# Second layer's expert tiles: scatters into choice buffers and a final sum, against a chain of accumulating scatters into the output

## The chip, the cores and the metric

One Trainium2 chip, one core. The metric is the device time of the kernel in microseconds (us), in fp32 throughout.

## What is computed

Two layers on 8 sequences of 128 tokens, 256 channels each (1024 tokens). Each layer is a mixer and a feed-forward part, both added to x. The change touches only the second layer's feed-forward part, a mixture of 32 experts of which each token takes 4. An expert takes at most 128 tokens (`CAP`), and each token's result is the weighted sum of its experts' results, plus a gated shared expert, plus x itself:

```python
w_topk, sel = jax.lax.top_k(probs, K)                       # K = 4 of E = 32
valid = pos < CAP                                           # CAP = 128
g = jnp.einsum('ech,ehf->ecf', buf, w_gate)
u = jnp.einsum('ech,ehf->ecf', buf, w_up)
y = jnp.einsum('ecf,efh->ech', jax.nn.silu(g) * u, w_down)
out = jnp.zeros((T, Hq), x.dtype).at[tok].add(gath * wv[:, None])
sh = jax.nn.sigmoid(x @ w_shared_gate) * (jax.nn.silu(x @ sw_gate) * (x @ sw_up) @ sw_down)
return inp + (out + sh).reshape(Bq, Sq, Hq)
```

## The kernel before

The kernel is one program of five engines with semaphores written by hand, in stages (blocks) that follow each other: first mixer, first feed-forward part (its 16 experts computed densely), second mixer (a scan along the tokens), second feed-forward part. Between blocks all engines meet.

**The scan stage** (lines 737 to 945). Beside the scan, which runs on VectorE (DVE) and ScalarE (ACT), SyncE (SP) does work ahead for the next stage: line 773 writes zeros from the tile ZR to the DRAM tensor `y_rows1` (4 x 1024 rows of 1 KB) in eight DMAs of 512 KB; behind these it loads the first expert weights, lines 775 and 777. GpSimd (POOL) fills ZR and, at the end of its list, waits for the eight DMAs. ZR is also the scan's operand of zeros.

**The second feed-forward stage** (lines 970 to 1477). Its inputs X, 8 tiles of 128 tokens, stay in SBUF. In order:

- The normalized rows are written to DRAM (`xn_rows1`, line 1015), the router's 4 experts are chosen, and one-hot matmuls make three tables (`tables_out`, lines 1288 to 1295), one column per expert: SRC, the token of each of its 128 slots; WS, the weight; DST, the row of `y_rows1` that the slot's result goes to. DST is (choice k of the token) x 1024 + token. An unused slot gets a row past the end, and the scatter's bounds check leaves it out.
- Beside this TensorE (PE) computes the shared expert in 12 steps, six for each half of the tokens. DVE adds it to X, four tiles at a time (`add_shared`, line 1219); `s_added` counts these eight. The first four stand in step 7, the last four in the expert loop, at j = 1.
- The expert loop, 32 tiles j, one for each expert. POOL gathers 128 rows of `xn_rows1` into XG (line 1054), up to seven tiles ahead. PE transposes them (1418), ACT and DVE split them and the weights into a rounded part and a rest (1140, 1305; 1133, 1300), PE does gate and up (1431), ACT the silu (1117), DVE the product (1313), PE transposes (1440), ACT copies (1123), PE does down (1453), ACT writes the weighted result to Y (1149) and POOL scatters Y (1060).
- Y has four places (RING). ACT writes place j % 4 only when scatter j - 4 has landed. Each place has a semaphore of its own, so up to four scatters are in flight.
- SP loads weights as places come free (lines 1020 and 1026): 704 KB for two experts' gate and up, when the rests of the two experts before them in that place are made (`w_lo`), and 704 KB for four experts' down.
- The final sum. Because the four choices of a token lie in four buffers of `y_rows1`, SP reads buffer k back once the scatters that can write to it have landed (line 1033; the last in four pieces, line 1037). The places used are XN, XNT, CT and XG, which are free by then. DVE adds them to tiles 0 to 5 of X, POOL to tiles 6 and 7 (lines 1350, 1354, 1083, 1085), and SP writes X to the output in four DMAs (line 1044).

The order of POOL's list, which sets when gathers and scatters go out, is the only one around the change that is written out by hand:

```python
for j in range(GR - 1):
    gather(j)
for j in range(NT1):
    if j + GR - 1 < NT1:
        gather(j + GR - 1)
    scatter(j)
```

ACT's list has, in round j of the loop, `result_out(j - 3)` (Y), `hidden_out(j - 2)` (AT), `round_rows(j + 1)` (XGH), `silu_step(j)` and `round_weights(j + 2)` (W1H), in this order.

Of the kernel before, what the change touches and what calls it, by code (L numbers as in the profile page):

```python
# [20 lines left out]
P = 128  # L21
NB = 8
# [23 lines left out]
UNUSED = 8192.0  # L46
# [19 lines left out]
def build(nc, x, ctx_t, toep, d_skip, gate0, wall, decay, first, norm_w,  # L66
          gate1, w1_1, w2_1, swall, out):
    stack = ExitStack()
    with stack:
# [44 lines left out]
        y_dram = nc.dram_tensor("y_rows1", [K1 * NTOK, C], F32, kind="Internal").ap()  # L114
# [625 lines left out]
        zero_rows = sem("zero_rows")  # L740
# [5 lines left out]
        with ExitStack() as sc:  # L746
# [22 lines left out]
            def _(sp):  # L769
                sp.wait_ge(c_zero, 1)  # L770
                z = y_dram.rearrange("(g p r) c -> g p (r c)", p=P, r=4)
                for g in range(8):
                    sp.dma_start(z[g], ZR[:, :]).then_inc(zero_rows, 16)
# [6 lines left out]
            @block.gpsimd  # L780
            def _(gp):
                nc.gpsimd.memset(ZR[:, :], 0.0).then_inc(c_zero, 1)
                nc.gpsimd.tensor_scalar(LIFT[:, :], FIRST[:, :], -1.0, TOP, ALU.mult, ALU.add).then_inc(c_lift, 1)
                nc.gpsimd.memset(STEP[:, :, :, 0:1], HIGH).then_inc(c_pad, 1)
                nc.gpsimd.memset(EE[:, :, :, 0:1], 1.0).then_inc(c_pad, 1)
                gp.wait_ge(zero_rows, 16 * 8)
# [160 lines left out]
        def wait_choice(eng, k):  # L947

            if k < K1 - 2:
                eng.wait_ge(back_first, 16 * (K1 - 2))  # L950
            else:
                eng.wait_ge(back_next, 16)

# [3 lines left out]
        d_counts = sem("d_counts"); d_onehot = sem("d_onehot"); d_table = sem("d_table"); tables_ok = sem("tables_ok")  # L957
# [4 lines left out]
        scattered = [sem(f"scattered{i}") for i in range(RING)]  # L962
        tx = sem("tx"); xgh = sem("xg_hi"); xgl = sem("xg_lo"); gu = sem("gu"); silu = sem("silu")
        hidx = sem("hid_experts"); ta = sem("ta"); at = sem("at"); dn = sem("dn"); yout = sem("yout")
        w_hi = sem("w_hi"); w_lo = sem("w_lo"); stored = sem("stored")
        back_first = sem("back_first"); back_next = sem("back_next")
        back_last = [sem(f"back_last{i}") for i in range(NB // 2)]
        v_summed = sem("v_summed"); p_summed = sem("p_summed")
        NS = 2 * NSC
        DT = 6  # L970

        with ExitStack() as sr:
            def rb(name, shape, dt=F32):
# [23 lines left out]
            back = [XN[:, :, :]] + [t[:, :, :, :].rearrange("p k b t -> p (k b t)").rearrange(  # L997
                "p (i c) -> p i c", i=NB) for t in (XNT, CT)] + [XG[:, :, :]]
# [14 lines left out]
            def _(sp):  # L1013
# [9 lines left out]
                for g in range(WR // 2, E1 // 2):  # L1023
                    sp.wait_ge(w_lo, 2 * g - WR + 2)
# [4 lines left out]
                yv = y_dram.rearrange("(k i p) c -> k p i c", k=K1, p=P)  # L1029
                for k in range(K1 - 1):  # L1030
                    for r in range(RING):
                        sp.wait_ge(scattered[r], 16 * ((E1 - K1 + k + 1 + RING - 1 - r) // RING))
                    sp.dma_start(back[k], yv[k]).then_inc(back_first if k < K1 - 2 else back_next, 16)
                for r in range(RING):
                    sp.wait_ge(scattered[r], 16 * ((NT1 + RING - 1 - r) // RING))
                for q in (3, 0, 1, 2):
                    sp.dma_start(back[K1 - 1][:, 2 * q:2 * q + 2, :],
                                 yv[K1 - 1][:, 2 * q:2 * q + 2, :]).then_inc(back_last[q], 16)
                for q in range(NB // 2):
                    if 2 * q < DT:  # L1040
                        sp.wait_ge(v_summed, q + 1)
                    else:
                        sp.wait_ge(p_summed, 1)
                    sp.dma_start(out[2 * q:2 * q + 2].rearrange("b p c -> p b c"),
                                 X[:, 2 * q:2 * q + 2, :]).then_inc(stored, 16)
                sp.wait_ge(stored, 16 * (NB // 2))

            @block.gpsimd
            def _(gp):
# [8 lines left out]
                def scatter(j):  # L1058
                    gp.wait_ge(yout, j + 1)
                    nc.gpsimd.indirect_dma_start(  # L1060
                        y_dram, bass.IndirectOffsetOnAxis(ap=DST[:, j:j + 1], axis=0),
                        Y[:, j % RING, :], None, bounds_check=K1 * NTOK - 1,
                        oob_is_err=False).then_inc(scattered[j % RING], 16)
# [9 lines left out]
                for j in range(GR - 1):  # L1073
                    gather(j)
                for j in range(NT1):
# [3 lines left out]

                gp.wait_ge(s_added, NB)  # L1080
                for k in range(K1 - 1):
                    wait_choice(gp, k)
                    p_link(nc.gpsimd.tensor_tensor(X[:, DT:, :], X[:, DT:, :], back[k][:, DT:, :], ALU.add))
                gp.wait_ge(back_last[3], 16)
                nc.gpsimd.tensor_tensor(X[:, DT:, :], X[:, DT:, :], back[K1 - 1][:, DT:, :],
                                        ALU.add).then_inc(p_summed, 1)

            @block.scalar
            def _(act):
# [54 lines left out]
                def result_out(j):  # L1144

                    act.wait_ge(dn, j + 1)
                    if j >= RING:
                        act.wait_ge(scattered[j % RING], 16 * (j // RING))
# [29 lines left out]
            def _(dve):  # L1178
# [109 lines left out]
                def tables_out():  # L1288
                    dve.wait_ge(d_table, K1)
                    v_do(nc.vector.tensor_copy(WS[:, :], tab[:, NT1:]))  # L1290
                    v_link(nc.vector.tensor_scalar(DZ[:, :], tab[:, 0:NT1], 0.0, UNUSED, ALU.is_equal, ALU.mult))
# [3 lines left out]
                    nc.vector.engine_nop().then_inc(tables_ok, 1)  # L1295

# [49 lines left out]

                dve.wait_ge(s_added, NB)
                for k in range(K1 - 1):
# [207 lines left out]
```

## Time and profile before

| | us |
|---|---|
| median of 3 runs | 549.44 (548.09 to 549.79) |
| the profiled execution | 549.48 |
| its span, first to last instruction | 547.6 |
| mean granted clock of TensorE | 0.916 of full speed |
| busy, PE / weight loads / DVE / ACT / POOL | 444.8 / 364.7 / 325.1 / 217.2 / 197.5 |
| expert loop, first result in Y to the last | 433.91 to 523.44 |
| last instruction of the final sum | 543.25 |

Times in the rows are microseconds from the start of the span, unless a column is marked ns. PE is the matmul row of TensorE and PEld its weight loads. A row of a DMA issue on POOL is the time in which POOL makes the transfer's descriptors, 0.95 to 1.7 us, and "landing" is counted from the start of that issue to the transfer's semaphore. SPq, POOLq, DVEq and ACTq are the queues of instructions that only issue, wait or signal. The tensor that the program calls `y_rows1` stands as y_rows in the rows, W1_1 and W2_1 both stand as W (line 1026 loads gate and up, line 1020 down), and the output is out_x.

### The profile page before, as it was taken

Reading aid. Unit: us, or ns where it says so; the run is one execution under the profiler, and the core shown is the slowest. Engines: PE = TensorE matmul, PEld = TensorE weight load, DVE = VectorE, ACT = ScalarE, POOL = GpSimd, SP = SyncE. Lnnn points to the kernel's source line nnn. Section 1 sums busy time; section 2 is a strip of 40 time slices with the busy share of each in tenths; the row PEclk is TensorE's granted clock in tenths of the full one; section 3 lists DMA queues with packets and bytes.
Section 4 is the critical chain, followed back from the end, with each engine's and each line's share of the span. In section 5 each row is a group of like instructions: output and inputs, shape, how many; then the busy total and the mean of one; then the engine's idle time right before and its main releaser. Section 6 shows DMA issues by size and latency. Waiting matters only on the chain. (4 is left out here: it accounts for less than half of the span.)

```text
span 547.6 us, 6784 instructions
## 1 busy us (share of the span) xinstructions
PE 444.8 (81%) x2316; PEld 364.7 (67%) x2316; DVE 325.1 (59%) x588; ACT 217.2 (40%) x401; POOL 197.5 (36%) x173
## 2 busy tenths in 40 slices
PE   0899629989999999999997367189999979787910
PEld 0544328878888888888886323168889868786810
DVE  4799973724544443654535798835894655464516
ACT  1301045423433444454331673154232667575700
POOL 3399621014333333323321000040001676766535
PEclk9999959999999999999999777668999998897975
DMA  8700020074432332422200860020000587886584
GB/s 305 302 1 0 1 58 1 1 185 157 134 123 79 135 110 93 135 95 78 78 0 1 309 210 0 1 77 2 0 1 11 181 267 231 290 259 220 162 260 157
DMA packets 23482, 64.53 MB, mean 118 GB/s; under 512 B 3586, under 2 KB 10891, under 8 KB 22488
## 3 DMA queue, kind: packets, MB, share of 16 engines
q1 hardware_dynamic: 19512, 55.78, 31.7%
q0 software_dynamic: 3072, 8.12, 4.6%
q8 instruction: 19, 0.31, 0.2%
q10 hardware_dynamic: 864, 0.19, 0.2%
q14 instruction: 15, 0.12, 0.1%
HBM read 53.80 MB, written 10.55 MB: 118 GB/s over the span
## 5 line engine op out<-in xcount | busy, mean ns | idle before, releaser
L512 POOL TENSOR_TENSOR SGW<-SGF,CWB 128x512 f32<-128x512 f32 x44 | 60.3, 1370 | 148.5 <-ACT SGF L532 116.9
L687 PE MATMUL PS<-XHI,WHI 128*128 128x512 f32 x200 | 79.0, 395 | 2.0 <-DVE HF L585 1.6
L687 PE MATMUL PS<-XLO,WHI 128*128 128x512 f32 x200 | 78.6, 393 | 0.0
L687 PE MATMUL PS<-XHI,WLO 128*128 128x512 f32 x200 | 78.1, 390 | 0.0
L538 ACT ACTIVATE HHI<-HF 128x512 fp32r<-128x512 f32 x50 | 31.6, 632 | 107.4 <-DVE HF L585 79.0
L585 DVE TENSOR_TENSOR HF<-SGW,PS 128x512 f32<-128x512 f32 x44 | 30.3, 688 | 73.8 <-POOL SGW L512 73.8
L1054 POOL DMA_INDIRECT XG<-xn_rows,SRC x32 | 34.2, 1069 | 66.6 <-DVEq L1295 57.2
L700 PE MATMUL PS<-WHI,HLO 128*128 128x256 f32 x200 | 56.6, 283 | 0.0
L700 PE MATMUL PS<-WLO,HHI 128*128 128x256 f32 x200 | 56.6, 283 | 0.0
L700 PE MATMUL PS<-WHI,HHI 128*128 128x256 f32 x200 | 56.5, 283 | 0.0
L592 DVE TENSOR_TENSOR HLO<-HF,HHI 128x512 fp32r<-128x512 f32 x50 | 34.6, 691 | 28.6 <-ACT HHI L538 27.9
L1060 POOL DMA_INDIRECT y_rows<-Y,DST x32 | 35.0, 1095 | 25.4 <-ACT Y L1149 19.4
L687 PEld LDWEIGHTS PS<-XHI,WHI 128*128 128x128 f32 x200 | 38.0, 190 | 9.2 <-issue 2.6
L687 PEld LDWEIGHTS PS<-XHI,WLO 128*128 128x128 f32 x200 | 37.7, 189 | 8.2
L687 PEld LDWEIGHTS PS<-XLO,WHI 128*128 128x128 f32 x200 | 37.9, 189 | 6.1
L173 PE MATMUL PS<-IDENT,XN 128*128 128x128 f32 x48 | 11.0, 423 | 37.1 <-DVEq L164 27.2
L700 PEld LDWEIGHTS PS<-WHI,HHI 128*128 128x128 f32 x200 | 38.2, 191 | 2.1 <-DVE HLO L592 0.2
L700 PEld LDWEIGHTS PS<-WLO,HHI 128*128 128x128 f32 x200 | 38.2, 191 | 1.8
L700 PEld LDWEIGHTS PS<-WHI,HLO 128*128 128x128 f32 x200 | 38.2, 191 | 0.0
L297 POOL TENSOR_TENSOR KV<-CT 128x1024 f32<-128x1024 f32 x16 | 30.8, 1943 | 16.6 <-PE PS L398 9.1
L1453 PE MATMUL PS<-W,AT 88*128 88x256 f32 x128 | 35.4, 401 | 1.7 <-ACT AT L1123 1.2
L1300 DVE TENSOR_TENSOR W1L<-W,W1H 128x704 fp32r<-128x704 f32 x32 | 28.5, 891 | 12.1 <-ACT W1H L1133 12.1
(224 smaller groups left out, 959.0 us busy)
## 6 DMA issues: line engine op xcount, KB each, us to landing
W<-in_w SPq DMA_DIRECT2D x24, 704.0 KB, 6.1
WRAW<-in_wall SPq DMA_DIRECT2D x25, 384.0 KB, 4.4
CWB<-cw_rows SPq DMA_DIRECT2D x8, 512.0 KB, 3.9
y_rows<-ZR SPq DMA_DIRECT2D x8, 512.0 KB, 5.5
SWRAW<-in_swall SPq DMA_DIRECT2D x1, 2304.0 KB, 10.3
TOEP<-in_toep SPq DMA_DIRECT2D x4, 512.0 KB, 10.5
CWB<-cw_rows SPq DMA_DIRECT2D x4, 448.0 KB, 3.8
CWB<-cw_rows SPq DMA_DIRECT2D x4, 384.0 KB, 3.5
```

The lines of the kernel that those rows point to most:

```text
L173: last = nc.tensor.transpose(PS[:, 4 + n, j * P:(j + 1) * P], XN[:, b, k * P:(k + 1) * P], IDENT[:, :])
L297: nc.gpsimd.tensor_tensor(KV[:, h % KVR, :, :, :], c.rearrange("p n (i o) -> p n i o", o=1).broadcast_to([P, KT * NB, HD, HD]), c.rearrang ...
L512: nc.gpsimd.tensor_tensor(SGW[:, n % 2, :], SGF[:, n % 2, :], CWB[:, y % CWR, h * HT:(h + 1) * HT], ALU.mult).then_inc(f_weighted, 1)
L538: nc.scalar.activation(HHI[:, n % 3, :], HF[:, n % 2, :], ACT.Copy).then_inc(f_hhi, 1)
L585: nc.vector.tensor_tensor(HF[:, n % 2, :], factor[:, n % 2, :], PS[:, b_up + n % 2, :], ALU.mult).then_inc(f_hid, 1)
L592: nc.vector.tensor_tensor(HLO[:, n % 3, :], HF[:, n % 2, :], HHI[:, n % 3, :].bitcast(F32), ALU.subtract).then_inc(f_hlo, 1)
L687: last = nc.tensor.matmul(PS[:, bank, :], w[:, n // 2 % WCH, at:at + P], a[:, k, tokens(n), :].rearrange("p b t -> p (b t)"), start=(m == ...
L700: last = nc.tensor.matmul(out_, a[:, n % 3, t * P:(t + 1) * P], w[:, n // 2 % WCH, KT * 2 * P:], start=(c == 0 and t % 2 == 0 and m == 0), ...
L1054: nc.gpsimd.indirect_dma_start(XG[:, j % GR, :], None, xn_dram, bass.IndirectOffsetOnAxis(ap=SRC[:, j:j + 1], axis=0)).then_inc(gathered[j ...
L1060: nc.gpsimd.indirect_dma_start(y_dram, bass.IndirectOffsetOnAxis(ap=DST[:, j:j + 1], axis=0), Y[:, j % RING, :], None, bounds_check=K1 * N ...
L1300: nc.vector.tensor_tensor(W1L[:, e % WR, :, :], W1_1[:, e % WR, :, :], W1H[:, e % WR, :, :].bitcast(F32), ALU.subtract).then_inc(w_lo, 1)
L1453: last = nc.tensor.matmul(PS[:, b_dn + j % 2, 0:C], AT[:, j % 2, k, :], W2_1[:, j % WR2, k, :], start=(k == 0), stop=(k == 1))
```

## The change

The output in DRAM gets 128 more rows (dump rows), which the host cuts off. X, when the shared expert is in it, is written to the output by SP in two halves; this stands ahead of the first weight load of SP's loop. Each scatter then adds Y to the output's rows in DRAM (`compute_op=ALU.add`). Since two experts can add to the same row, scatter j waits until scatter j - 1 has landed, and scatter 0 until both halves of X have; all scatters share one semaphore. Unused slots of an expert go to the dump rows, one for each slot; DVE makes the new targets with four more instructions behind `tables_ok`. The zero fill of `y_rows1`, its semaphore and POOL's wait for it are gone, and so are the reads of the four buffers, the final additions and the last output write. ACT writes Y's place for tile j when scatter j - 4 has landed, as before.

```diff
...
 TOP = 30.0
-UNUSED = 8192.0
 GR = 8
...
         xn_dram = nc.dram_tensor("xn_rows1", [NTOK, C], F32, kind="Internal").ap()
-        y_dram = nc.dram_tensor("y_rows1", [K1 * NTOK, C], F32, kind="Internal").ap()
         cw_dram = nc.dram_tensor("cw_rows", [E0, NTOK], F32, kind="Internal").ap()
...
         ring_w2 = [sem(f"ring_down{i}") for i in range(WR2 // 4)]
-        zero_rows = sem("zero_rows")
         c_std = sem("c_std"); c_var = sem("c_var"); c_xn = sem("c_xn"); c_tp = sem("c_tp"); c_step = sem("c_step")
...
             def _(sp):
-                sp.wait_ge(c_zero, 1)
-                z = y_dram.rearrange("(g p r) c -> g p (r c)", p=P, r=4)
-                for g in range(8):
-                    sp.dma_start(z[g], ZR[:, :]).then_inc(zero_rows, 16)
                 for g in range(WR // 2):
...
                 nc.gpsimd.memset(EE[:, :, :, 0:1], 1.0).then_inc(c_pad, 1)
-                gp.wait_ge(zero_rows, 16 * 8)
...
-        def wait_choice(eng, k):
-
-            if k < K1 - 2:
-                eng.wait_ge(back_first, 16 * (K1 - 2))
-            else:
-                eng.wait_ge(back_next, 16)
-
         d_var = sem("d_var"); d_std = sem("d_std"); d_ms = sem("d_ms"); d_msr = sem("d_msr"); d_inp = sem("d_inp")
...
         d_logit = sem("d_logit"); d_shifted = sem("d_shifted"); d_exp = sem("d_exp"); d_sel = sem("d_sel")
-        d_counts = sem("d_counts"); d_onehot = sem("d_onehot"); d_table = sem("d_table"); tables_ok = sem("tables_ok")
+        d_counts = sem("d_counts"); d_onehot = sem("d_onehot"); d_table = sem("d_table"); tables_ok = sem("tables_ok"); targets_ok = sem("targets_ok")
         s_gate = sem("s_gate"); s_up = sem("s_up"); s_silu = sem("s_silu"); s_hid = sem("s_hid")
...
         gathered = [sem(f"gathered{i}") for i in range(GR)]
-        scattered = [sem(f"scattered{i}") for i in range(RING)]
+        scattered = sem("scattered")
         tx = sem("tx"); xgh = sem("xg_hi"); xgl = sem("xg_lo"); gu = sem("gu"); silu = sem("silu")
         hidx = sem("hid_experts"); ta = sem("ta"); at = sem("at"); dn = sem("dn"); yout = sem("yout")
-        w_hi = sem("w_hi"); w_lo = sem("w_lo"); stored = sem("stored")
-        back_first = sem("back_first"); back_next = sem("back_next")
-        back_last = [sem(f"back_last{i}") for i in range(NB // 2)]
-        v_summed = sem("v_summed"); p_summed = sem("p_summed")
+        w_hi = sem("w_hi"); w_lo = sem("w_lo"); base_out = sem("base_out")
         NS = 2 * NSC
-        DT = 6
...
-            back = [XN[:, :, :]] + [t[:, :, :, :].rearrange("p k b t -> p (k b t)").rearrange(
-                "p (i c) -> p i c", i=NB) for t in (XNT, CT)] + [XG[:, :, :]]
             block = sr.enter_context(nc.Block())
...
                 for g in range(WR // 2, E1 // 2):
+                    if g == WR // 2:
+                        for h in range(2):
+                            sp.wait_ge(s_added, 4 * h + 4)
+                            sp.dma_start(out[h * HT:(h + 1) * HT, :].rearrange("(i p) c -> p i c", p=P),
+                                         X[:, 4 * h:4 * h + 4, :]).then_inc(base_out, 16)
                     sp.wait_ge(w_lo, 2 * g - WR + 2)
...
                         load_down(g // 2)
-                yv = y_dram.rearrange("(k i p) c -> k p i c", k=K1, p=P)
-                for k in range(K1 - 1):
-                    for r in range(RING):
-                        sp.wait_ge(scattered[r], 16 * ((E1 - K1 + k + 1 + RING - 1 - r) // RING))
-                    sp.dma_start(back[k], yv[k]).then_inc(back_first if k < K1 - 2 else back_next, 16)
-                for r in range(RING):
-                    sp.wait_ge(scattered[r], 16 * ((NT1 + RING - 1 - r) // RING))
-                for q in (3, 0, 1, 2):
-                    sp.dma_start(back[K1 - 1][:, 2 * q:2 * q + 2, :],
-                                 yv[K1 - 1][:, 2 * q:2 * q + 2, :]).then_inc(back_last[q], 16)
-                for q in range(NB // 2):
-                    if 2 * q < DT:
-                        sp.wait_ge(v_summed, q + 1)
-                    else:
-                        sp.wait_ge(p_summed, 1)
-                    sp.dma_start(out[2 * q:2 * q + 2].rearrange("b p c -> p b c"),
-                                 X[:, 2 * q:2 * q + 2, :]).then_inc(stored, 16)
-                sp.wait_ge(stored, 16 * (NB // 2))
+                sp.wait_ge(scattered, 16 * NT1)
...
                     gp.wait_ge(yout, j + 1)
+                    if j == 0:
+                        gp.wait_ge(base_out, 32)
+                    else:
+                        gp.wait_ge(scattered, 16 * j)
                     nc.gpsimd.indirect_dma_start(
-                        y_dram, bass.IndirectOffsetOnAxis(ap=DST[:, j:j + 1], axis=0),
-                        Y[:, j % RING, :], None, bounds_check=K1 * NTOK - 1,
-                        oob_is_err=False).then_inc(scattered[j % RING], 16)
+                        out, bass.IndirectOffsetOnAxis(ap=DST[:, j:j + 1], axis=0),
+                        Y[:, j % RING, :], None, compute_op=ALU.add).then_inc(scattered, 16)
...
                     gather(j)
+                gp.wait_ge(targets_ok, 1)
                 for j in range(NT1):
...
                     scatter(j)
-
-                gp.wait_ge(s_added, NB)
-                for k in range(K1 - 1):
-                    wait_choice(gp, k)
-                    p_link(nc.gpsimd.tensor_tensor(X[:, DT:, :], X[:, DT:, :], back[k][:, DT:, :], ALU.add))
-                gp.wait_ge(back_last[3], 16)
-                nc.gpsimd.tensor_tensor(X[:, DT:, :], X[:, DT:, :], back[K1 - 1][:, DT:, :],
-                                        ALU.add).then_inc(p_summed, 1)
...
                     if j >= RING:
-                        act.wait_ge(scattered[j % RING], 16 * (j // RING))
+                        act.wait_ge(scattered, 16 * (j - RING + 1))
                     nc.scalar.activation(Y[:, j % RING, :], PS[:, b_dn + j % 2, 0:C], ACT.Copy,
...
                     v_do(nc.vector.tensor_copy(WS[:, :], tab[:, NT1:]))
-                    v_link(nc.vector.tensor_scalar(DZ[:, :], tab[:, 0:NT1], 0.0, UNUSED, ALU.is_equal, ALU.mult))
+                    v_link(nc.vector.tensor_scalar(DZ[:, :], tab[:, 0:NT1], 0.0, float(NTOK), ALU.is_equal, ALU.mult))
                     v_link(nc.vector.scalar_tensor_tensor(DF[:, :], tab[:, 0:NT1], -1.0, DZ[:, :], ALU.add, ALU.add))
...
                     nc.vector.engine_nop().then_inc(tables_ok, 1)
+                    v_do(nc.vector.tensor_scalar(DZ[:, :], DZ[:, :], VAL[:, 0, 0:1], 1.0 / NTOK, ALU.mult, ALU.mult))
+                    v_link(nc.vector.tensor_copy(DF[:, :], SRC[:, :]))
+                    v_link(nc.vector.tensor_tensor(DF[:, :], DF[:, :], DZ[:, :], ALU.add))
+                    nc.vector.tensor_copy(DST[:, :], DF[:, :]).then_inc(targets_ok, 1)
...
-                dve.wait_ge(s_added, NB)
-                for k in range(K1 - 1):
-                    wait_choice(dve, k)
-                    v_link(nc.vector.tensor_tensor(X[:, 0:DT, :], X[:, 0:DT, :], back[k][:, 0:DT, :], ALU.add))
-                for q in range(DT // 2):
-                    dve.wait_ge(back_last[q], 16)
-                    pair = slice(2 * q, 2 * q + 2)
-                    nc.vector.tensor_tensor(X[:, pair, :], X[:, pair, :], back[K1 - 1][:, pair, :],
-                                            ALU.add).then_inc(v_summed, 1)
-
             @block.tensor
...
         args.append(nc.dram_tensor(f"in_{name}", v.shape, mybir.dt.from_np(v.dtype), kind="ExternalInput").ap())
-    out = nc.dram_tensor("out_x", (NB, P, C), F32, kind="ExternalOutput").ap()
+    out = nc.dram_tensor("out_x", (NTOK + P, C), F32, kind="ExternalOutput").ap()
     build(nc, *args, out)
     r = run_bass_kernel_spmd(nc, [arrays], core_ids=[0])
-    return r.results[0]["out_x"]
+    return r.results[0]["out_x"][:NTOK].reshape(NB, P, C)
```

## Rows read from the trace of the kernel before

**Rows 1.** The header: span and mean granted clock of the core.

```profile
core 0: 547.6 us, clock 0.916
```

**Rows 2.** Pieces of the chain that ended last: start, length, what.

```profile
347.58 1.28 ACT L1091
...
456.23 0.03 POOLq L1060
456.26 0.74 issue
457.00 8.21 DMA y_rows<-Y,DST
...
520.76 4.90 DMA y_rows<-Y,DST
...
525.72 6.27 DMA XNT<-y_rows
```

**Rows 3.** By stretch: us, PE, PEld, DVE, ACT, POOL busy, PE clock, DMA share, GB/s.

```profile
302.00:316.00 14.00, 5.26 (x32) 5.07 (x32) 9.66 (x24) 9.98 (x15) 1.31 (x4) 0.74 0.87 330
...
436.00:460.00 24.00, 19.94 (x113) 18.26 (x112) 13.18 (x25) 16.10 (x41) 17.64 (x16) 0.93 0.78 252
460.00:485.00 25.00, 21.48 (x122) 19.09 (x120) 13.86 (x26) 17.30 (x44) 18.28 (x17) 0.93 0.85 261
...
512.00:518.00 6.00, 6.00 (x38) 5.38 (x37) 3.76 (x8) 4.80 (x13) 2.84 (x3) 1.00 0.40 121
```

**Rows 4.** The tile y_rows: ns of a scatter's issue, first and last start; landing.

```profile
L1060 POOL DMA_INDIRECT y_rows<-Y,DST x32: 985/1019/1676, 435.2 to 524.7; - x32
...
DMA to landing us min/median/max: 2.4/5.6/9.0
```

**Rows 5.** Timeline of POOL: start, length, line, what, idle before and its releaser.

```profile
508.07 0.98 POOL L1054 DMA_INDIRECT XG<-xn_rows,SRC  x1 [0.30 <-issue]
509.59 1.02 POOL L1060 DMA_INDIRECT y_rows<-Y,DST  x1 [0.55 <-issue]
...
516.38 0.99 POOL L1060 DMA_INDIRECT y_rows<-Y,DST  x1 [1.28 <-ACT Y L1149]
```

**Rows 6.** The gathers' line L1054 (the 32 into XG).

```profile
DMA to landing us min/median/max: 2.7/4.7/9.5
```

**Rows 7.** DMA issues, us to landing: at 516.38, at 524.68, around 424.63, outputs.

```profile
y_rows<-Y,DST POOLq DMA_INDIRECT x1, 3.3
...
y_rows<-Y,DST POOLq DMA_INDIRECT x1, 3.0
...
W<-in_w SPq DMA_DIRECT2D x1, 704.0 KB, 4.2
...
out_x<-X SPq DMA_DIRECT2D x4, 256.0 KB, 2.3
```

**Rows 8.** Timeline of SP: zero fill, two weight loads, the last output writes.

```profile
303.18 7.88 SPq L773 DMA_DIRECT2D y_rows<-ZR  x8
...
424.63 0.35 SPq L1026 DMA_DIRECT2D W<-in_w  x1
...
433.69 0.34 SPq L1026 DMA_DIRECT2D W<-in_w  x1
...
543.28 0.91 SPq L1044 DMA_DIRECT2D out_x<-X  x2
```

**Rows 9.** Timeline of DVE: behind the tables; the last four additions.

```profile
423.11 0.69 DVE L1205 TENSOR_TENSOR HF<-SGF,PS 128x512 f32<-128x512 f32 x1 [1.90 <-PE PS L1395]
...
430.97 1.65 DVE L1219 SCALAR_TENSOR_TENSOR X<-PS,SIG,X 128x256 f32<-128x256 f32 x4
```

**Rows 10.** Timeline of ACT: rounding for expert 4 and Y for tile 0.

```profile
432.59 0.78 ACT L1133 ACTIVATE W1H<-W 128x704 fp32r<-128x704 f32 x1
433.91 0.47 ACT L1149 ACTIVATE Y<-PS,WS 128x256 f32<-128x256 f32 x1 [0.54 <-PE PS L1453]
```

**Rows 11.** The line L1219: ns, first and last start.

```profile
L1219 DVE SCALAR_TENSOR_TENSOR X<-PS,SIG,X x8: 475/476/479, 402.1 to 432.1; 128x256 f32<-128x256 f32 x8
```


## Prediction

> **What bounds the kernel now.** I read the header first: the span is 547.6 us [rows 1]; with the 549.48 us of the profiled execution some 1.9 us lie outside it, and the median of the runs (549.44) is the same to 0.04 us, so the sum can be compared with both. Then the chain that ended last: the last piece of the expert loop on it is a scatter issued at 520.76; from there it runs through the read of a choice buffer, issued at 525.72, into the additions [rows 2]. The last scatter of all, issued at 524.68, lands 3.0 later, at 527.7 [rows 4, 7]; from there to 547.6 nothing but reads, additions and the output write is left, 19.9 us. That is what the change can take away.
>
> Next the expert loop in stretches [rows 3]. Where weights and rows move (436 to 508) the DMA engines are busy 0.78 to 0.85 of the time; where only scatters are left (512 to 518) PE is full and the DMA share is 0.40. Over the whole loop the scatters are issued from 435.2 to 524.7 [rows 4], so the pace is 89.5 / 31 = 2.89 us a tile; undisturbed, four of them from 509.59 to 516.38 are 2.26 us apart [rows 5]. In this kernel up to four scatters may be in flight, and that hides how long each takes.
>
> How long each takes is in the views by tile and of the issues: a scatter lands 5.6 us after its issue in the median (2.4 to 9.0 over all) [rows 4], a gather 4.7 (2.7 to 9.5) [rows 6]. The one issued at 516.38 with no weights moving took 3.3 [rows 7]; the quickest, 2.4, was issued at 518.70, as quiet, and the slowest, 9.0, at 480.95 behind two weight loads. Last, what lies between a wait's release and the POOL instruction: the queue passes its wait at 456.23 in 0.03, and the issue begins 0.74 later [rows 2]. I take 0.77.
>
> **The change part by part.**
>
> *The chain (the decision).* Now scatter j waits until scatter j-1 has landed. A step is then landing plus 0.77 us. With the plain scatter and nothing else moving, landing is 2.4 to 3.3, middle 2.9 [rows 4, 7]: 3.7 us a step, already more than the loop's 2.89. The gather issued between two scatters (0.98 us and 0.30 ahead of it [rows 5]) lies within the flight and costs nothing on this path. What is queued behind the waiting instruction: on POOL gather j+8, which has seven tiles of lead; on ACT, Y's write for tile j+4 waits for scatter j, and behind it stand the next tiles' AT, XGH, silu and W1H, so PE, DVE and the weight loads fall to the chain's pace.
>
> *The addition in DRAM.* The trace has no accumulating DMA. Lower bound: 0, if reading the old row overlaps reading Y. I exclude a gain, since the bytes written are the same and more are read. Upper bound: a whole read of the rows before the write; the quickest gather lands in 2.7 us, of which 0.98 is its issue [rows 5, 6], so 1.7. I take 1.0, a little above the middle, since each row read comes from DRAM as a gather's does. The former scatter skipped unused slots, the new one sends them to dump rows; it is within this term.
>
> *Load on the chain.* As the chain slows the tiles, the same traffic spreads. Traffic of the loaded stretch, share about 0.82 over 72 us, would fill about 22 steps of 5.7 us, 125 us, at share 0.47. Between 2.9 us (share 0.3, the quiet end) and 5.6 (share 0.82) this gives 3.9 us of landing, by a straight line; bounds 3.4 and 5.6. Weight loads stop when PE, some eight tiles ahead of the chain (four tiles of Y, two of PSUM, two of weights), has released the last ring place, so 22 steps are loaded and 10 are quiet.
>
> *The start.* SP must send the base rows before its first weight load of the loop, and the second half waits for `s_added` 8: the last of the four additions ends at 432.6 [rows 9]. Today SP issues the load for experts 4 and 5 at 424.63 and the next at 433.69 [rows 8]. It will be issued at 433.1, behind 512 KB of output, and land at about 439: a 704 KB load takes 4.2 there [rows 7], 512 KB about 1.7 more. ACT rounds expert 4 at 432.59, directly ahead of Y's write for tile 0 at 433.91 [rows 10]; both now wait for 439. Rounding 0.78, Y 0.47, dispatch 0.77: scatter 0 at 441.0 instead of 435.2. The wait on `base_out` has passed by then: issue 432.7 plus about 3.5 for 512 KB (256 KB take 2.3 [rows 7]). The first half goes out at about 404, behind the four additions that begin at 402.1 [rows 11], before any wait for a load or gather: 0, hidden under the shared expert's matmuls, and at most 4 us if it weren't.
>
> *Sum.* Scatter 0 at 441.0; 22 loaded landings of 3.9 + 1.0 make 107.8; 10 quiet ones of 2.9 + 1.0 make 39.0; 31 gaps of 0.77 make 23.9. The last scatter lands at 611.7. From the last output issue at about 543.8 plus 2.3 to the end of the span are 1.5 us today [rows 7, 8]: span 613.2, time 615. So of the 19.9 us behind the last landing 1.5 are left, and that landing comes 84 us later.
>
> *The zero fill.* Eight 512 KB writes of ZR and the POOL wait behind them go. They lie from 303 to about 316 [rows 3, 8], where DVE is busy 9.66 of 14 us and no compute instruction waits for them: 0. The stage lasts until 347.57, where the next one's first table load stands [rows 2], 31 us behind the last of them; without that cover the eight issues are worth 7.88 us. ZR itself stays. The loads of W1_1 and W2_1 behind them on SP only come earlier, for a stage that begins at 347.57.
>
> *Four more DVE instructions* in the tables: about 0.2 each like their neighbours, 0.8 us, in the 1.90 us that DVE idles before 423.11 [rows 9]; without that cover 0.8. POOL's wait for `targets_ok` stands behind seven gathers: 0.
>
> **A page of the skill.** For the landing my rows give 2.4 to 3.3 us quiet. The Trainium skill, "DMA: Bandwidth & Descriptors", section "Anatomy of one DMA — SWDGE (gpsimd) path", puts such a transfer at a fixed 2.0 us plus bytes over 436 GB/s, mostly the write receipt. An estimate by it: 128 KB make 2.3 us, against the 4.9 and 3.9 that the sum takes. The trace agrees at 518.70 (2.4) and not in the median (5.6).
>
> **The rivals.**
> 1. *Faster: the chain hides behind the tiles.* The release to issue gap overlaps the landing, the addition is free and the weights don't disturb it, so that a step is at most 2.89 and the tiles set the pace: 441.0 + 32 x 2.89 = 533.5, plus 3.4, is 537 us. It decides from a step of (547.6 - 1.5 - 441.0) / 32 = 3.29 us. For it: the landing of 2.4 at 518.70. An estimate by the skill's page above comes out here too, as 32 x 2.3 = 74 us of chain are less than the tiles' 92. Against: 2.4 + 0.77 holds only if every step is the quickest in the trace; the median alone is 5.6. Chance 0.04; a step in the few hundredths that would give no change, 0.02.
> 2. *Light chain.* Addition free, loaded landing 3.4, quiet 2.4: 441.0 + 74.8 + 24.0 + 23.9 + 3.4 = 567 us. Slower still. Chance 0.20.
> 3. *The chain collides with the loads.* Each landing frees a Y place, PE bursts, frees weights, and SP's 704 KB go out beside the next scatter, so landing stays at 5.6 whatever the mean share: 22 x 6.6 + 10 x 3.9 give 652 us. For it: 8.2 and 9.0 us where a scatter met two loads [rows 2, 4]. Against: of the 20 loads left in the loop only six are a second one right behind a first. Chance 0.18.
> 4. *The addition is a gather and then a scatter,* on every engine one after the other: 5.6 + 4.7 loaded, 2.7 + 2.9 quiet, so 441.0 + 226.6 + 56.0 + 23.9 + 3.4 = 751 us. Against: nothing but the pipelining that other DMAs show. Chance 0.10.
>
> That the change does less than it says is hardly open: all scatters share one semaphore and wait for 16 x j.
>
> **How the numbers follow.** Forecast 615 us, chance 0.46. The range takes in the light case with the start unmoved (567 - 5.8 = 561) and the upper bounds together: 441.0 + 22 x (5.6 + 1.7) + 10 x (3.3 + 1.7) + 23.9 + 3.4 = 679. Left out are rival 4, rival 1 and some of the edges, together about 0.2. About 0.3% (1.6 us) is what a measurement of this kernel can tell from no change. Slower: 0.46 + 0.20 + 0.18 + 0.10 = 0.94; same 0.02; faster 0.04.
>
> **What would show it.** Scatters issued 5 to 6 us apart in the loaded part and 4.5 to 5 at the end, each on the chain that ended last together with the "issue" gap of 0.7 to 0.8; nothing of DVE or POOL behind the last of them. A quiet landing of 3.9 shows the addition's 1.0; of 2.9, that it is free; of 5.6, rival 4. W1_1's load for experts 4 and 5 issued at 433, W1H for expert 4 near 439 and scatter 0 near 441 show the start. PE mostly idle in the loop, perhaps at the lower clock, with no effect, as its 2.26 us a tile could double and still be under a step; if steps are near 4.5 this cover is gone. The forecast is wrong if steps come out under 3.3 us, or if many scatters take 8 us and more.

## The result and the profile after

The changed kernel takes 625.13 us in the median of 4 runs (624.08 to 626.23), the kernel before 548.77 (548.02 to 549.79): a ratio of 1.140, with a 95% interval of 1.136 to 1.144. The span of the profiled execution is 623.5 us; before it was 547.6 [rows 1].

The end of the chain that ended last (start, length, what) answers to [rows 2]:

```profile
593.75 3.82 DMA out_x<-Y,DST
597.57 0.02 issue
597.59 0.02 ACTq L1111
597.61 0.05 issue
597.65 0.48 ACT Y L1112
598.14 0.18 issue
598.32 3.66 DMA out_x<-Y,DST
...
607.30 3.79 DMA out_x<-Y,DST
611.10 0.03 issue
611.12 0.02 POOLq L1030
611.14 0.71 issue
611.85 3.81 DMA out_x<-Y,DST
```

The final sum is gone from it, and scatter follows scatter. A trap in reading it: between 597.57 and 598.32 the view names ACT's write of Y. But scatter j does not wait for the Y that is written then; one landing releases both, ACT's write of a later tile (which takes 0.48) and POOL's wait, and POOL's dispatch takes longer. Where no tile of Y is left to write, from 607.30 on, the view names POOL's queue and the 0.71 us behind it, and the step is as long: 611.85 - 607.30 = 4.55 us beside 598.32 - 593.75 = 4.57.

The view of the scatters' line (ns of a scatter's issue, least, median and greatest; first and last start; landing) answers to [rows 4]:

```profile
L1031 POOL DMA_INDIRECT out_x<-Y,DST x32: 1552/1588/1977, 438.5 to 616.4; - x32
...
DMA to landing us min/median/max: 3.7/3.9/9.7
```

The issue alone grew from 1.02 to 1.59 us. The 31 steps take 177.9 us, 5.74 each, where they took 89.5. POOL's timeline shows that the mean hides two kinds (start, length, line, what, idle before):

```profile
500.48 1.59 POOL L1031 DMA_INDIRECT out_x<-Y,DST  x1 [1.79 <-ACT Y L1112]
502.37 0.99 POOL L1021 DMA_INDIRECT XG<-xn_rows,SRC  x1 [0.30 <-issue]
505.88 1.59 POOL L1031 DMA_INDIRECT out_x<-Y,DST  x1 [2.53 <-ACT Y L1112]
507.77 0.99 POOL L1021 DMA_INDIRECT XG<-xn_rows,SRC  x1 [0.30 <-issue]
510.55 1.59 POOL L1031 DMA_INDIRECT out_x<-Y,DST  x1 [1.78 <-ACT Y L1112]
512.45 0.99 POOL L1021 DMA_INDIRECT XG<-xn_rows,SRC  x1 [0.30 <-issue]
520.44 1.59 POOL L1031 DMA_INDIRECT out_x<-Y,DST  x1 [7.01 <-ACT Y L1112]
522.33 0.99 POOL L1021 DMA_INDIRECT XG<-xn_rows,SRC  x1 [0.30 <-issue]
525.01 1.59 POOL L1031 DMA_INDIRECT out_x<-Y,DST  x1 [1.69 <-ACT Y L1112]
```

Steps of 5.40, 4.67, 9.89 and 4.57 us. Over the whole loop most are 4.4 to 4.9, four are 5.3 to 5.4, one is 6.4, and six are 8.5 to 10.5; above 4.6 us a step the six have 30 us and all 31 have 35. The step of 6.4 follows a scatter that was issued at 582.87 and took 5.6 us to land with no load beside it; no run explains it. SP's timeline, and the landings of the scatters issued at 448.04 and 500.48, show what they stand beside:

```profile
447.97 0.33 SPq L1010 DMA_DIRECT2D W<-in_w  x1
448.35 0.38 SPq L999 DMA_DIRECT2D W<-in_w  x1
452.52 10.48 SPq L1010 DMA_DIRECT2D W<-in_w  x2
...
500.20 10.78 SPq L1010 DMA_DIRECT2D W<-in_w  x2
```

```profile
out_x<-Y,DST POOLq DMA_INDIRECT x1, 9.5
...
out_x<-Y,DST POOLq DMA_INDIRECT x1, 4.6
```

The scatter issued at 448.04 met two loads of 704 KB at once and a third before it had landed; the one of 500.48 met one, and took 4.6. The other five slow ones were each issued within 1.2 us of a pair of loads, and took 7.7 to 9.7. The stretches answer to [rows 3] (us, PE, PEld, DVE, ACT and POOL busy, PE clock, DMA share, GB/s):

```profile
485.00:510.00 25.00, 14.24 (x57) 11.71 (x56) 6.89 (x13) 8.86 (x22) 10.89 (x9) 0.73 0.60 138
510.00:560.00 50.00, 28.83 (x112) 23.62 (x112) 13.87 (x25) 17.28 (x41) 20.63 (x16) 0.73 0.55 130
...
590.00:623.00 33.00, 4.87 (x14) 2.72 (x13) 0.00 (x0) 1.96 (x5) 10.09 (x7) 0.56 0.25 28
```

PE idles a good part of the time and its granted clock falls to a mean of 0.73 of full speed. In the loop neither costs anything: from scatter 1 on, ACT had written each scatter's Y 1.4 to 20 us before the landing that the scatter waited for. Before, the loaded stretches had 252 and 261 GB/s [rows 3]. At the loop's start ACT's timeline, against [rows 10], shows the late weights:

```profile
437.06 0.79 ACT L1096 ACTIVATE W1H<-W 128x704 fp32r<-128x704 f32 x1 [6.83 <-DMA W<-in_w]
437.76 0.46 ACT L1112 ACTIVATE Y<-PS,WS 128x256 f32<-128x256 f32 x1
```

From the first gather to scatter 0 it was 435.20 - 421.57 = 13.63 us and is 438.49 - 419.11 = 19.38, so the start costs 5.75 us. All of it begins 2.5 us earlier here than before, in the stages ahead of the loop. Whether the change has a share in that is open: over all traces of this study the first gather starts at 419.8 to 423.4 us in kernels with four choice buffers and at 418.6 to 420.6 in the others, and at 420.2 in the changed kernel with the zero fill put back (run 11).

### The profile page after: what moved, and what is told of

Same layout as the page of the kernel before. It is cut to its first block and busy times, and to the rows that moved or that the text cites. A ratio compares the mean times of both kernels' runs of the same rounds, so it can differ in the third digit from the quotient of the medians.

```text
span 623.5 us, 6744 instructions
## 1 busy us (share of the span) xinstructions
PE 471.2 (76%) x2316; PEld 382.1 (61%) x2316; DVE 314.9 (51%) x586; ACT 219.1 (35%) x401; POOL 201.8 (32%) x169
## 3 DMA queue, kind: packets, MB, share of 16 engines
q0 software_dynamic: 6144, 8.39, 8.1%
## 5 line engine op out<-in xcount | busy, mean ns | idle before, releaser
L1031 POOL DMA_INDIRECT out_x<-Y,DST x32 | 51.2, 1599 | 106.2 <-ACT Y L1112 92.1
L1375 PE MATMUL PS<-IDENT,XG 128*128 128x128 f32 x64 | 17.0, 356 | 53.0 <-DMA XG<-xn_rows,SRC 53.0
L1410 PE MATMUL PS<-W,AT 88*128 88x256 f32 x128 | 45.3, 489 | 12.7 <-ACT AT L1086 12.3
L1021 POOL DMA_INDIRECT XG<-xn_rows,SRC x32 | 32.1, 1003 | 65.1 <-DVEq L1258 55.7
L1272 DVE TENSOR_TENSOR XGL<-PS,XGH 128x256 fp32r<-128x256 f32 x32 | 13.6, 425 | 77.3 <-ACT XGH L1103 77.2
L1375 PEld LDWEIGHTS PS<-IDENT,XG 128*128 128x128 f32 x64 | 8.5, 170 | 64.8 <-DMA XG<-xn_rows,SRC 64.0
L1410 PEld LDWEIGHTS PS<-W,AT 88*128 88x128 f32 x128 | 31.7, 259 | 17.9 <-ACT AT L1086 13.5
## 6 DMA issues: line engine op xcount, KB each, us to landing
SWRAW<-in_swall SPq DMA_DIRECT2D x1, 2304.0 KB, 10.5
```

Of the source, the lines that this page charges most:

```text
L1021: nc.gpsimd.indirect_dma_start(XG[:, j % GR, :], None, xn_dram, bass.IndirectOffsetOnAxis(ap=SRC[:, j:j + 1], axis=0)).then_inc(gathered[j ...
L1031: nc.gpsimd.indirect_dma_start(out, bass.IndirectOffsetOnAxis(ap=DST[:, j:j + 1], axis=0), Y[:, j % RING, :], None, compute_op=ALU.add).th ...
L1375: last = nc.tensor.transpose(PS[:, b_tx + j % 2, k * P:(k + 1) * P], XG[:, j % GR, k * P:(k + 1) * P], IDENT[:, :])
L1410: last = nc.tensor.matmul(PS[:, b_dn + j % 2, 0:C], AT[:, j % 2, k, :], W2_1[:, j % WR2, k, :], start=(k == 0), stop=(k == 1))
```

## The experiments

The theory: the loop now goes by the landing of one scatter after the other, a step of landing plus 0.77 us, to which the addition in DRAM adds about 1 us, and weight loads add the rest. The rival: the addition in DRAM is what is slow, chain or not. Each ratio is to the kernel before on the same chip; it took 547.1 to 548.8 us there, so a difference between two experiments can be off by as much.

**1. The chain without the addition.**

```diff
-                        Y[:, j % RING, :], None, compute_op=ALU.add).then_inc(scattered, 16)
+                        Y[:, j % RING, :], None).then_inc(scattered, 16)
```

> The changed kernel with the chain kept and the addition taken out: each scatter overwrites its rows, so the output is not the sum (the addition in DRAM is left out). Theory chain: a step is landing plus 0.77 us, and the addition is worth about 1.0 us of each landing (quiet steps 4.6 in the changed kernel, 3.7 here; a scatter's issue back from 1.59 to 1.0), the slow steps stay: 625 - 32 x 0.9 = about 596 us. Rival, the addition is the cost and a chain of plain scatters keeps up with the tiles: under 560 us.

Measured: 589.07 us, ratio 1.073 (1.068 to 1.078). The rival falls: without any addition the changed kernel is still 41 us slower than the kernel before. POOL's timeline in the quiet end:

```profile
565.18 0.96 POOL L1031 DMA_INDIRECT out_x<-Y,DST  x1 [2.21 <-ACT Y L1112]
568.37 0.96 POOL L1031 DMA_INDIRECT out_x<-Y,DST  x1 [2.22 <-ACT Y L1112]
```

A plain step is 3.19 us, 0.96 of issue and 2.22 until the next. With the addition (the last scatter: 1.55 and, ahead of it, 3.01 idle) it is 4.56. So the addition costs 1.37 us a step, 0.59 of it in POOL's issue and 0.79 behind it.

**2. The addition without the chain.** In the kernel before; each row of the zeroed buffers gets one addition, so no scatter need wait for another.

```diff
-                        oob_is_err=False).then_inc(scattered[j % RING], 16)
+                        oob_is_err=False, compute_op=ALU.add).then_inc(scattered[j % RING], 16)
```

> The kernel before with its scatters accumulating into the zeroed choice buffers, which gives the same rows; no chain, four in flight, final sum kept. Theory chain: only POOL's longer issue shows, 1.6 + 1.0 + 2 x 0.3 = 3.2 us a tile against 2.9, so 0 to 12 us over the kernel before: 549 to 561 us. Rival, the addition itself is slow in the DMA engines: 590 us or more.

Measured: 560.1 us, ratio 1.018 (1.012 to 1.024), 12 us more, of which the 31 steps of the loop have 9. POOL's timeline:

```profile
486.45 1.59 POOL L1060 DMA_INDIRECT y_rows<-Y,DST  x1 [0.30 <-issue]
488.35 1.42 POOL L1054 DMA_INDIRECT XG<-xn_rows,SRC  x1 [0.30 <-PE PS L1418]
490.07 1.59 POOL L1060 DMA_INDIRECT y_rows<-Y,DST  x1 [0.30 <-issue]
```

POOL issues back to back, most steps 3.18 to 3.23 us; that is the pace now, and the scatters' landing (6.3 us in the median) is hidden. Beside each other, runs 1 and 2 say that neither half alone makes the 76 us: the addition is worth 12 us without a chain and 36 on it (625.1 - 589.1). In the loop alone it is 9 us against 38 (177.9 - 140.0).

**3. The chain in the kernel before.**

```diff
                     gp.wait_ge(yout, j + 1)
+                    if j >= 1:
+                        gp.wait_ge(scattered[(j - 1) % RING], 16 * ((j - 1) // RING + 1))
```

> The kernel before with one wait more: scatter j waits until the plain scatter j-1 has landed; choice buffers and final sum kept. Theory chain: quiet steps 3.7, a slow step of 8 to 10 us in every fourth tile, on average 4.8 against 2.9, so 549 + 31 x 1.9 = about 608 us (595 to 615). Rival, addition: under 560 us.

Measured: 599.22 us, ratio 1.093 (1.088 to 1.099). One wait, 51 us. Its scatters are issued from 434.9 to 580.1: 145.2 us for the 31 steps, 4.68 each, as the 4.8 expected. The total is lower than the expected 608, though inside its range, since the end is shorter: from the last issue to the end of the span it is 15.1 us, before 23.0. The last two steps are slow (5.7 us), and the first buffers are read beside them. The quiet steps, 3.18 to 3.30 us, are not shorter than those of run 1, 3.17 to 3.23, so the dump rows, which run 1 has and this one hasn't, cost nothing that can be seen.

**4. Two chains,** even and odd experts into two zeroed buffers, X kept in SBUF and both buffers read and added at the end; targets and dump rows as in the changed kernel.

```diff
+                    if j >= 2:
+                        gp.wait_ge(scattered[j % 2], 16 * (j // 2))
                     nc.gpsimd.indirect_dma_start(
-                        y_dram, bass.IndirectOffsetOnAxis(ap=DST[:, j:j + 1], axis=0),
+                        y_side[j % 2], bass.IndirectOffsetOnAxis(ap=DST[:, j:j + 1], axis=0),
```

> Accumulating scatters into two zeroed side buffers, even and odd experts, each buffer a chain of its own; X stays in SBUF, and the final sum reads two buffers instead of four. Theory chain: a chain's step of 4.6 us has two tiles' time, so the chain is off the path and POOL sets the pace with 3.2 to 3.9 us a tile, 100 to 120 us of loop against 92; the tail is some 7 us shorter: 550 to 570 us. Rival, addition: about 600 us, as the changed kernel less its start.

Measured: 570.61 us, ratio 1.041 (1.036 to 1.046). Scatters from 432.0 to 547.2, 3.72 us each: quiet ones at POOL's pace of 3.19, but with stops, as this one behind a scatter that landed beside three weight loads:

```profile
515.35 1.59 POOL L1059 DMA_INDIRECT y_rows<-Y,DST  x1 [5.25 <-DMA y_rows<-Y,DST]
517.25 0.99 POOL L1051 DMA_INDIRECT XG<-xn_rows,SRC  x1 [0.30 <-issue]
518.54 1.59 POOL L1059 DMA_INDIRECT y_rows<-Y,DST  x1 [0.30 <-issue]
```

Giving each chain two tiles' time (and sending no base rows ahead) takes back 54 of the 76 us; the time is 0.6 us over the upper edge of what was expected. It isn't enough to beat the kernel before: with the additions POOL's two issues and two gaps alone make 3.2 us a tile, more than the 2.89 of before.

**5. The changed kernel with loads by single experts.** SP loads 352 KB and 176 KB for each expert, instead of 704 KB for two and 704 KB for four.

```diff
-                for g in range(WR // 2, E1 // 2):
+                for e in range(WR, E1):
...
+                    sp.wait_ge(w_lo, e - WR + 1)
+                    sp.dma_start(W1_1[:, e % WR, :, :], w1_1[:, e, :, :]).then_inc(ring_w1[e % WR], 16)
+                    if e >= WR2:
+                        sp.wait_ge(dn, e - WR2 + 1)
+                        sp.dma_start(W2_1[:, e % WR2, :, :], w2_1[:, e, :, :]).then_inc(ring_w2[e % WR2], 16)
```

> The changed kernel with the expert weights loaded by SP one expert at a time (352 KB and 176 KB) instead of in 704 KB for two and for four; same bytes. Theory lumps: the seven slow steps of 8 to 10 us in the changed kernel come from scatters that stand behind two or three 704 KB loads; by single experts (1.8 us of data beside each scatter) no step is over 6.5 us and the loop falls by 20 to 30 us: 597 to 605 us. Rival, the bytes count wherever they stand: 620 to 630 us.

Measured: 603.21 us, ratio 1.099 (1.094 to 1.104), 22 us less for the same bytes, 20 by the differences to the kernel before on each chip. The 31 steps take 156.7 us instead of 177.9, 21 less. Its scatters:

```profile
L1024 POOL DMA_INDIRECT out_x<-Y,DST x32: 1552/1588/2172, 438.6 to 595.3; - x32
...
DMA to landing us min/median/max: 3.6/3.9/6.4
```

The longest landing falls from 9.7 to 6.4; most steps go 4.6 and 5.2 in turn while weights are loaded. Three steps were 7.0 to 7.2, over the 6.5 expected: two right at the start and one later. The slow steps of the changed kernel, which the expectation counts as seven, are six.

**6. The base rows' second half behind the first weight load.**

```diff
-                    if g == WR // 2:
-                        for h in range(2):
+                    if g in (WR // 2, WR // 2 + 1):
+                        for h in (g - WR // 2,):
```

> The changed kernel with the second half of the base rows sent behind the weight load for experts 4 and 5, not ahead of it. Theory start: Y of tile 0 is written near 431.5 again, the base rows' landing at about 434.5 releases scatter 0 at about 435.5 instead of 438.5, and the end moves by as much: 622 us. Rival, the first slow step absorbs it: 625 us, no change.

Measured: 621.17 us, ratio 1.133 (1.128 to 1.138). Scatter 0 is issued at 435.4 and the last at 612.4, against 438.5 and 616.4, so in the traces the gain is kept to the end. The totals alone would not settle it, since the intervals of the two ratios overlap (1.133 here, 1.140 for the changed kernel, each give or take 0.004 to 0.005). From the first gather (420.25) to scatter 0 it is 15.1 us instead of 19.4.

**7. No weight loads in the loop,** and waits only for the first ones, so that the later experts compute with the wrong weights.

```diff
-                    sp.dma_start(W1_1[:, s2:s2 + 2, :, :], w1_1[:, 2 * g:2 * g + 2, :, :]).then_inc(ring_w1[s2 // 2], 16)
...
-                    sp.dma_start(W2_1[:, s4:s4 + 4, :, :],
-                                 w2_1[:, 4 * q:4 * q + 4, :, :]).then_inc(ring_w2[s4 // 4], 16)
```

> The changed kernel without the weight loads inside the loop (experts from 4 on compute with the weights of the first ones; their loads are left out). Theory: all steps near 4.6 us, no slow ones, 438.5 less the start's delay of 6 plus 31 x 4.6 and the end: 580 to 590 us. Rival, the slow steps come from the gathers or from PE and not from the loads: over 605 us.

Measured: 588.4 us, ratio 1.074 (1.070 to 1.079).

```profile
L1028 POOL DMA_INDIRECT out_x<-Y,DST x32: 1552/1587/2327, 435.2 to 578.9; - x32
...
DMA to landing us min/median/max: 3.6/3.8/4.6
```

The slow steps are gone: 143.7 us for 31 steps, 4.63 each, with gathers still there. The loads' whole share in the loop is 177.9 - 143.7 = 34 us.

**8. Loads by single experts in the kernel before,** the edit of run 5.

> The kernel before with weights loaded one expert at a time. PE waits 28 us for gathers in its loop, every fourth tile, behind lumps of loads. Theory lumps: gathers land in time and the pace goes from 2.9 towards 2.5 us a tile: 535 to 543 us. Rival, the bytes count, or SP's issues get in the way: 547 to 552 us.

Measured: 539.85 us, ratio 0.984 (0.980 to 0.988). The scatters go from 433.4 to 517.5, 2.71 us a tile instead of 2.89. POOL's timeline shows what sets the pace now:

```profile
471.71 1.02 POOL L1053 DMA_INDIRECT y_rows<-Y,DST  x1 [0.30 <-issue]
473.04 0.98 POOL L1047 DMA_INDIRECT XG<-xn_rows,SRC  x1 [0.30 <-issue]
474.32 1.02 POOL L1053 DMA_INDIRECT y_rows<-Y,DST  x1 [0.30 <-issue]
```

2.61 us, two issues and two gaps back to back: POOL's own limit, on which 12 of the 31 steps stand.

**9. The kernel before with a semaphore of its own for the first buffer's read.**

```diff
-                eng.wait_ge(back_first, 16 * (K1 - 2))
+                eng.wait_ge(back_first[k], 16)
```

> The kernel before with one semaphore for each of the first two choice buffers' reads, so that the addition of buffer 0 starts when it is there (about 527) and not with buffer 1 (532.1). The additions behind it then wait for their own reads (532.0, 535.2): 2 to 3 us less, 545 to 546 us. Rival, the reads set the end of the sum: within 1 us of the kernel before.

Measured, from 12 runs: 545.71 us, ratio 0.9974 (0.9952 to 0.9997). It is just faster: the interval reaches from 0.2 us to 2.6, and the expected 2 to 3 us are at its edge. DVE's timeline of it:

```profile
525.22 1.76 DVE L1350 TENSOR_TENSOR X<-X,XN 128x1536 f32<-128x1536 f32 x1 [7.60 <-DMA XN<-y_rows]
529.39 1.76 DVE L1350 TENSOR_TENSOR X<-X,XNT 128x1536 f32<-128x1536 f32 x1 [2.41 <-DMA XNT<-y_rows]
532.41 1.76 DVE L1350 TENSOR_TENSOR X<-X,CT 128x1536 f32<-128x1536 f32 x1 [1.27 <-DMA CT<-y_rows]
534.21 3.90 DVE L1354 TENSOR_TENSOR X<-X,XG 128x512 f32<-128x512 f32 x3
```

The additions now wait for the reads, as said.

**10. Runs 8 and 9 together.**

> The kernel before with single-expert weight loads and the early first addition together. If both act in different places they add up: 539.8 less 2 to 3, 537 us. Rival, without the weight lumps the reads come in the same order and the addition saves nothing: 540 us.

Measured: 538.35 us, ratio 0.984 (0.982 to 0.987), the lowest median of the study. Its interval overlaps that of run 8, so whether the early addition still adds something behind the small loads stays open.

**11. The zero fill put back into the changed kernel,** its eight writes and POOL's wait.

> The changed kernel with the zero fill of a DRAM buffer that nobody reads put back into the scan stage, with POOL's wait behind it. Theory: no engine waits for it, 0 us (within 2 us of 625). Rival, it delays the first weight loads or the scan: 2 us or more slower.

Measured: 624.77 us, ratio 1.1407 (1.1379 to 1.1436), against the changed kernel's own 1.1402: no cost can be seen, as costed, within the 2 to 3 us that the two intervals allow.

## Why the prediction came out as it did

The forecast was 615 us in a range of 561 to 679, slower with a chance of 0.94; measured were 625.1. The mechanism, a serial chain whose step is a landing plus the dispatch, is shown by runs 1 to 3 from both sides. By the terms of the sum:

- **The dispatch, 0.77 us:** measured 611.12 to 611.85, 0.73, or 0.75 from the landing, and 0.79 in the steps that have a gather. As predicted.
- **Quiet landing, 3.9 us:** measured 3.66 to 3.86 at the end and 3.8 in the median of run 7. The two parts were both off, and that they cancelled is luck: the plain landing is 2.4 and not the middle of 2.4 and 3.3 (run 1), the addition 1.37 and not 1.0. I had bounded the addition by DRAM reading alone, and 0.59 of it is POOL's longer issue, which that term did not hold.
- **Loaded landing, 4.9 us for 22 tiles:** this term was mis-sized, and its shape was wrong: the 22 landings are 5.3 us in the mean. The landings and gaps of the sum come to 170.7 us; measured from scatter 0 to the last landing they are 177.9 + 3.9 = 181.8, 11 more. A straight line in the mean DMA share says that every landing grows a little; in fact most keep 3.8, and every fourth or so takes 7.7 to 9.7. The third rival named the collision and had it at every step, and its price of 652 us is wrong for that reason. Run 7 puts all of the loads' share at 34 us, run 5 shows that 21 of them come from the lumps and not from the bytes; what the other 13 are made of was not taken apart. The count of loaded tiles was nearly right: the last slow landing is that of scatter 20. Two things in how the 4.9 was reached also deserve a word. The lower point of the line, a share of 0.3, is not the 0.40 of [rows 3] but that of the stretch behind it:

```profile
518.00:524.00 6.00, 4.18 (x20) 2.87 (x18) 0.34 (x1) 2.47 (x7) 2.96 (x3) 1.00 0.30 89
```

  Between 0.30 and 0.82 the line gives 3.8 us at 0.47, not 3.9, and by the 0.40 it would give 3.35 and a time near 603. So that the forecast came within 10 us owes something to the choice of that point. And the prediction named many scatters of 8 us and more as a sign of being wrong: five of 32 are, for the reason that its third rival gave.
- **The start, 5.8 us:** measured 5.75. By run 6, 4.3 of it come from the order of SP's list; the 1.5 left are the wait for the base rows' landing (434.5 there), since Y of tile 0 is written at 432.57, 12.3 us behind the first gather as in the kernel before (433.91 - 421.57).
- **The end, 1.5 us behind the last landing:** measured 623.5 - (616.4 + 3.9) = 3.2, 1.7 more than the sum had. The term was read from the wrong instruction. In both kernels the last to end is POOL's DRAIN, which closes the block (ns; start), and not what waits for a transfer to land:

```profile
L972 POOLq DRAIN  x1: 6943/6943/6943, 540.5 to 540.5; - x1
...
L953 POOLq DRAIN  x1: 7072/7072/7072, 616.2 to 616.2; - x1
```

  It ends 5.3 us behind the end of POOL's last work, before (the addition that ends at 542.10) as well as now (the last scatter's issue, which ends at 617.96) and in run 1, where the last transfer lands 1.4 us sooner. So the end stands 7.1 us behind the start of the last issue here and 6.5 in run 1, and the landing is not what sets it.
- **What comes off:** the stages ahead of the loop ended 2.5 us earlier than in the profile of before, which the sum did not foresee and no run explains. With 615.1 - 2.5 + 11.1 + 1.7 the sum is 625.4, and the profiled execution took 625.3.
- **Zero fill, four DVE instructions, first half of the base rows:** zero each. Run 11 shows it for the zero fill; the others were only read: behind the four instructions DVE still idles 1.09 us (1.90 before), and the first half was issued at 401.3, far from the loop.
- **The page of the skill:** by "Anatomy of one DMA — SWDGE (gpsimd) path" in the Trainium skill's "DMA: Bandwidth & Descriptors" a transfer of 128 KB was estimated at 2.3 us. Run 1 agrees well, its quiet steps leave 3.19 - 0.75 = 2.4 us of landing. It was right for a plain scatter with nothing beside it. The first rival, which it spoke for, falls by the addition and the loads; a plain quiet step, 3.19 us with the dispatch, is even a little under the limit that this rival had (105.1 / 32 = 3.28, written as 3.29).

Where the 76 us of the span are, with runs 1 and 7 to divide them: 31 plain quiet steps of 3.2 instead of 2.89 us make 9.7; the addition, up to 4.6 on each, 43.4; the excess over 4.6, nearly all of it the loads' collisions, 35.3; the later start 5.8; the final sum gone (19.9 + 3.0 us behind the last issue, now 3.2 + 3.9) 15.8 less; the earlier stages 2.5 less. Together 75.9, the difference of the spans, as it must be, since the three shares of the loop are cut from its 88.4 us. They overlap: run 1 gave 36 and not 43 for the addition as a whole, because its plain chain has 41 us above 3.19 a step (140.0 - 98.9) where this one has 35 above 4.6.

## What to carry to other kernels

Before an asynchronous transfer is made to wait for the one before it, multiply the steps by the full round trip (dispatch, issue, landing), not by the pace at which such transfers were issued: here four in flight had hidden landings of 5.6 us behind a pace of 2.89, and one wait turned them into 51 us. Put into one chain, everything that lengthens a transfer counts in full, the addition (12 us off the chain, 36 on it) and other queues' loads too. And a small transfer on a critical path wants its neighbours small: the same weight bytes in single-expert pieces saved 20 to 22 us with the chain and 7 in the kernel without it.

## What the runs showed of the hardware

- An accumulating scatter of 128 rows of 1 KB takes POOL 1.59 us to issue where the plain one takes 1.02, and the queue of POOL's transfers carried 6144 packets (below, the page's row) instead of 3072 for the same 64 transfers; run 1 is back at 3072. That descriptors for the second read are what POOL makes longer is argued from these counts, not shown.

```profile
q0 software_dynamic: 6144, 8.39, 8.1%
```

- A scatter that goes out beside two loads of 704 KB lands at about the time at which they are through: it takes 7.7 to 9.7 us (9.5 where a third load followed), 4.6 beside one that had just been issued, 3.8 beside none (5.6 once). Of the pair issued at 510.66 and 511.03 only 12 packets were left from 518.0 on, and the scatter issued at 510.55 landed at 519.65. How the engines share their time between the queues was not taken apart.
- POOL's DRAIN at the end of the last block, the only one in which POOL issues DMAs, ends 5.3 us behind the end of POOL's last instruction in all 13 traces. What it waits for in that time no run shows.
- In the final sum of the kernel before, DVE's additions of 128x1536 take 1.76 us or 2.70. They are 2.70 where POOL is in the middle of its own addition, and in run 9, where each starts 0.04 us ahead of POOL's, all are 1.76 with POOL's at 2.83. The rows of before:

```profile
532.13 2.83 POOL L1083 TENSOR_TENSOR X<-X,XN 128x512 f32<-128x512 f32 x1 [6.46 <-DMA XNT<-y_rows]
...
533.88 2.70 DVE L1350 TENSOR_TENSOR X<-X,XNT 128x1536 f32<-128x1536 f32 x1
```

  The Trainium skill, "SBUF — State Buffer", section "Who interferes with whom", has a rule that fits: a DVE instruction with two SBUF inputs contends with a GpSimd one that reads SBUF. The rows agree with it, but no run here tried it.
